# Gathered rows in fp16 halves, laid out by DMA transposes, and expert results in three planes

### What is the reference?

```python
# E, K = 12, 3; H = 256, I = 640; 2048 tokens
top_vals, top_idx = top_k(softmax(x @ Wr + br), K)
ew = softmax(top_vals)
for e in range(E):
    sel = top_idx == e                       # w_e: the mean of ew over the tokens that chose e
    h = relu(x @ w1[e] + b1[e]) @ w2[e] + b2[e]
    out = out + mask * (w_e * h)             # mask: tokens that chose e
pooled = out.mean(axis=1)                    # needs all rows of a batch
phi = sigmoid(relu(pooled @ Wp1 + bp1) @ Wp2 + bp2)
return out * (1 - (phi > 0.7) * 0.8)
```

### Which lines change?

Rows are normalised to 1024 times their value, split by GpSimd (in the second call ScalarE makes the high half) and stored as `[high 256 | low 256]` fp16, 1 KB as before. A gather brings both halves, and one DMA transpose on the SP queue lays out the block's 128 x 1024 halves as eight 128 x 128 tiles that the first layer reads. Every result goes by a plain scatter to a row of its own, in plane 0, 1 or 2 by which of its token's experts it is; three planes are read back and added. The table has three columns per unit, so that the plane is known.

```diff
+        XG = [carve(W * 2 * D, F16) for _ in range(2)]
+        XT = [carve(W * 2 * D, F16).rearrange("p (m r) -> p m r", r=P)]
...
             for e in range(E):
-                if e == E // 2:
-                    store_rows(0)
+                if e in STORE_BEFORE:
+                    store_rows(0, (STORE_BEFORE.index(e),))
...
+            def turn(f, b):
+
+                q = b % 2
+                sp.wait_ge(gathered[q], 16 * GATHERS[q] * f + 16 * (W * ((b - q) // 2) + units(b)))
+                sp.wait_ge(layer1, f * NB + b + 1)
+                sp.dma_start_transpose(XT[q][:, 0:4 * units(b), :],
+                                       XG[q][:, 0:units(b) * 2 * D]).then_inc(turned[q], 16)
...
-                    for lane in range(LANES):
-                        clear_sums(0, lane, 0, 1)
...
-                for lane, into in ((1, O2), (0, O)):
-                    sp.wait_ge(y_sent[lane], 16 * SCATTERS[lane] * (f + 1))
-                    for c in range(NC):
-                        tiles = slice(c * B, (c + 1) * B)
-                        sp.dma_start(into[:, tiles, :], sums_t[f][lane][:, tiles, :]).then_inc(sums_in[lane][c], 16)
+                for q in range(2):
+                    sp.wait_ge(y_sent[q], 16 * SCATTERS[q] * (f + 1))
+                for c in range(NC):
+                    tiles = slice(c * B, (c + 1) * B)
+                    for k in range(K):
+                        sp.dma_start(PL[k][c].rearrange("p (b d) -> p b d", b=B),
+                                     y_t[f][k][:, tiles, :]).then_inc(rows_in[k][c], 16)
...
             def gather(f, b):
 
                 q = b % 2
-                pool.wait_ge(transposed, f * NB + b + 1)
-                pool.sem_inc(pool_held, 1)
+                if f or b >= 2:
+                    pool.wait_ge(turned[q], 8 * (f * NB + b - q))
+                    pool.sem_inc(pool_held, 1)
...
-                        XG[q][:, u * D:(u + 1) * D], None, xn_dram[:, :],
+                        XG[q][:, u * 2 * D:(u + 1) * 2 * D], None, xn_dram[:, :],
...
-                    if b >= 1:
-                        pool.wait_ge(y_sent[u], 16 * (SCATTERS[u] * f + b))
-                        pool.sem_inc(pool_held, 1)
                     at = b * W + u
                     nc.gpsimd.indirect_dma_start(
-                        sums_dram[f][u][:, :],
+                        y_dram[f][:, :],
                         bass.IndirectOffsetOnAxis(ap=place[:, at:at + 1], axis=0),
-                        YO[q][:, u * D:(u + 1) * D], None, compute_op=ALU.add).then_inc(y_sent[u], 16)
+                        YO[q][:, u * D:(u + 1) * D], None).then_inc(y_sent[q], 16)
...
+            def split_rows(f):
+
+                for j in range(T // 2):
+                    tiles = XN[:, 2 * j:2 * j + 2, :]
+                    pool.wait_ge(xn_dve, 8 * f + j + 1)
+                    pool.wait_ge(xn_act, 8 * f + j + 1)
+                    if f == 0:
...
+                        nc.gpsimd.tensor_copy(XR[j][:, :, 0, :], tiles).then_inc(rows_high, 1)
+                    pool.wait_ge(rows_high, 8 * f + j + 1)
+                    nc.gpsimd.tensor_tensor(XR[j][:, :, 1, :], tiles, XR[j][:, :, 0, :],
+                                            ALU.subtract).then_inc(rows_low, 1)
...
-                def high(b, q):
-                    act.wait_ge(transposed, FREE + f * NB + b + 1)
-                    act.wait_ge(layer1, f * NB + b + 1)
-                    rows = slice(0, units(b) * P)
-                    nc.scalar.mul(XH[q][:, :, rows], TB[:, :, rows], X_SCALE).then_inc(xh_ready, 1)
...
-                        for part, src in ((0, XH), (0, XL), (1, XH)):
-                            ins = matmul(hidden(q, c)[:, rows], tiles[c][k][part], src[q][:, k, rows], n == 0, n == 5)
+                        for part, low in ((0, 0), (0, 1), (1, 0)):
+                            ins = matmul(hidden(q, c)[:, rows], tiles[c][k][part],
+                                         XT[q][:, (2 * u + low) * KC + k, :], n == 0, n == 5)
...
-                    pe.wait_ge(xl_ready, FREE + f * NB + b + 1)
+                    pe.wait_ge(turned[q], tcount(f, b, q))
...
-                        transposes(j * 2 + (u + 2), u)
                         first(j * 2 + (u + 1), 1 - u)
                         second(j * 2 + u, u)
...
-                def low(b, q):
-                    dve.wait_ge(xh_ready, f * NB + b + 1)
-                    rows = slice(0, units(b) * P)
-                    v.scalar_tensor_tensor(XL[q][:, :, rows], TB[:, :, rows], X_SCALE, XH[q][:, :, rows], ALU.mult,
-                                           ALU.subtract).then_inc(xl_ready, 1)
...
-                    v.tensor_tensor(Oc[:, c], Oc[:, c], O2c[:, c], ALU.add).then_inc(sums_added, 1)
+                    dve.wait_ge(rows_in[0][c], 16 * (f + 1))
+                    for k in (1, 2):
+                        dve.wait_ge(rows_in[k][c], 16 * (f + 1))
+                        v.tensor_tensor(PL[0][c], PL[0][c], PL[k][c], ALU.add).then_inc(sums_added, 1)
+                        dve.wait_ge(sums_added, 2 * (NC * f + c) + k)
```

More of the change, by code:

```diff
@@ L40 @@
 TOKENS = T * P
-SPARE = 2 * P
-LANES = 2
+SLOTS = K * TOKENS
 AHEAD = 4
@@ L79, in constants @@
     put("token1", P * np.arange(T)[None, :] + p[:, None] + 1)
-    put("pad_place", 1 + T * P + np.arange(NT)[None, :] % W * P + p[:, None])
+    put("pad_place", 1 + K * T * P + np.arange(NT)[None, :] * P + p[:, None])
     put("reset", (np.arange(E * T) % T != 0)[None, :])
@@ L111, in build @@
 def build(nc, x, w_qkvT, b_qkv, b_qkT, w_outT, b_out, Wr, br, w1, b1T, w2, b2, Wp1, bp1, Wp2, bp2, cst, dmask,
-          xn_dram, sums_dram, out):
+          xn_dram, y_dram, out):
     ctx = ExitStack()
@@ L203, in build @@
         YO = [carve(W * D) for _ in range(2)]
+        XT.append(carve(W * 2 * D, F16).rearrange("p (m r) -> p m r", r=P))
         temps_at = bufs_at + 288
@@ L209, in build @@
         O = XN
+        pair = 2 * D
+        XR_AT = [AHEAD * pair + j * pair if j < 2 else xn_at + (j - 2) * pair for j in range(T // 2)]
+        assert XR_AT[1] + pair <= bufs_at
+        XR = [A[:, at:at + pair].bitcast(F16).rearrange("p (i n d) -> p i n d", i=2, n=2) for at in XR_AT]
         junk = carve(SLOT, BF16, at=AR - SLOT // 2)
@@ L216, in build @@
         OHB = carve(ASSIGN * NT, F16, at=0).rearrange("p (g n a) -> p g n a", a=GROUP, n=NT)
-        O2 = A[:, bufs_at:bufs_at + T * D].rearrange("p (i d) -> p i d", i=T)
-        assert bufs_at + T * D <= xn_at
-        pooled_rows = A[0:B, 0:D]
+        chunk = B * D
+        pooled_at = bufs_at + T * D
+        assert pooled_at + D <= xn_at
+        pooled_rows = A[0:B, pooled_at:pooled_at + D]
+        rest_at = [0, chunk, 2 * chunk, xn_at + T * D]
+        assert 3 * chunk <= bufs_at and rest_at[3] + chunk <= AR
+        PL = [[A[:, at:at + chunk] for at in starts]
+              for starts in ([xn_at + c * chunk for c in range(NC)], [bufs_at + c * chunk for c in range(NC)], rest_at)]
         OHA = carve(ASSIGN * P, F16, at=xn_at).rearrange("p (g n a) -> p g n a", a=GROUP, n=P)
@@ L256, in build @@
         BEX = carve(E)
+        TF = carve(NT)
+        KF = carve(NT)
+        KN = carve(NT)
         DF = carve(ASSIGN)
@@ L307, in build @@
         xt_high = sem("xt_high")
+        rows_high = sem("rows_high")
+        rows_low = sem("rows_low")
         scaled = sem("scaled")
@@ L335, in build @@
         dve_held = sem("dve_held")
-        transposed = sem("transposed")
-        xh_ready = sem("xh_ready")
-        xl_ready = sem("xl_ready")
+        turned = [sem(f"turned{q}") for q in range(2)]
         layer1 = sem("layer1")
@@ L345, in build @@
         y_sent = [sem(f"y_sent{q}") for q in range(2)]
-        sums_in = [[sem(f"sums_in{lane}_{c}") for c in range(NC)] for lane in range(LANES)]
+        rows_in = [[sem(f"rows_in{k}_{c}") for c in range(NC)] for k in range(K)]
+        place_ready = sem("place_ready")
         ones_ready = sem("ones_ready")
@@ L355, in build @@
         zeros_ready = sem("zeros_ready")
-        sums_cleared = [sem(f"sums_cleared{f}") for f in range(2)]
         raw_ready = sem("raw_ready")
@@ L399, in build @@
         GATHERS = (NB // 2 * W, NB // 2 * W - 1)
-        SCATTERS = (NB, NB - 1)
-        CLEARS = 6
-        WARM = 17
+        SCATTERS = (NB // 2 * W, NB // 2 * W - 1)
+        WARM = 12
+        STORE_BEFORE = (7, 9, 11)
         TAIL = ((0, 2), (2, 4), (4, IC))
@@ L409, in build @@
         xn_t = xn_dram.rearrange("(i p) d -> p i d", p=P)
-        sums_t = [[s[0:TOKENS, :].rearrange("(i p) d -> p i d", p=P) for s in lanes] for lanes in sums_dram]
+        y_t = [y[0:SLOTS, :].rearrange("(k i p) d -> k p i d", k=K, p=P) for y in y_dram]
         calls = (0, 1)
@@ L440, in _, with store_rows @@
             sp.dma_start(Wp1_s[:, :, :], Wp1.rearrange("(k p) j -> p k j", p=P)).then_inc(small_in, 16)
[L441 to L446, removed]
+            def store_rows(f, groups):
```

(156 more changed lines are left out.)

33 lines of the change are left out of this document (9 added, 24 removed).

### Where does the old version spend its time?

How to read it: one execution, slowest core, us unless ns; L and a number is a source line. 1 busy time by engine, 2 the same in 40 slices (tenths; PEclk the granted TensorE clock), 3 DMA queues, 4 the chain that set the end, 5 groups by cost and what they waited for, 6 DMA issues and landing times.

```text
span 787.1 us, 21195 instructions
## 1 busy us (share of the span) xinstructions
PE 652.3 (83%) x7600; PEld 564.8 (72%) x7601; DVE 485.0 (62%) x1027; ACT 333.3 (42%) x944; POOL 372.4 (47%) x258
## 2 busy tenths in 40 slices
PE   1434777999999999769999997249999999999974
PEld 1323776998998998237888885148998999999831
DVE  6977897454454454157898988953554554454514
ACT  2977986434435444013232323036444445435400
POOL 0004176888888885211101000033888888888520
PEclk9856889999999999878999997559999999999997
DMA  9996633465665543810000002012444444444383
GB/s 298 374 374 200 202 48 49 94 131 111 131 129 112 93 74 41 233 54 2 2 0 0 0 2 98 11 57 97 70 72 73 74 67 73 73 73 70 46 218 128
DMA packets 72583, 79.79 MB, mean 101 GB/s; under 512 B 6304, under 2 KB 64928, under 8 KB 72160
## 3 DMA queue, kind: packets, MB, share of 16 engines
q0 software_dynamic: 22656, 30.95, 24.4%
q1 hardware_dynamic: 49888, 48.35, 18.9%
HBM read 48.08 MB, written 31.20 MB: 101 GB/s over the span
## 4 chain that ended last, share of the span: by engine, by line
PE 61%; DVE 13%; issue 8%; DMA 7%; ACT 7%; SPq 3%; ACTq 1%; DVEq 1%; POOL 0%; POOLq 0%
PE PS L820 57%; DMA expert_sums<-A,place 4%; PE PS L877 3%; ACT A L720 2%; DVE W L1235 2%; DMA A<-expert_sums 2%; DMA W<-w 1%; ACT A L601 1%; SPq L452 1%; ACT A L695 1%; ACT W L609 1%; ACT A L645 1%; DVE A L1591 1%; DVE A L1450 1%; DVE A L1298 1%
## 5 line engine op out<-in xcount | busy, mean ns | idle before, releaser
L820 PE MATMUL PS<-A,W 128*128 128x128 f16 (+1 forms) x3796 | 250.0, 228 | 15.3 <-DVE W L1235 9.7
L820 PEld LDWEIGHTS PS<-A,W 128*128 (+1 forms) x3796 | 241.5, 107 | 22.1 <-DVE W L1235 10.6
L529 POOL DMA_INDIRECT A<-xn_rows,token x118 | 163.5, 1386 | 180.1 <-DVE token L1414 118.8
L820 PE MATMUL PS<-W,A 128*128 (+1 forms) x1898 | 237.9, 281 | 4.8 <-issue 2.4
L547 POOL DMA_INDIRECT expert_sums<-A,place x118 | 195.7, 1659 | 73.2 <-issue 39.5
L720 ACT ACTIVATE A<-PS,b1s 128x128 f32<-128x128 f32 x600 | 161.1, 391 | 159.5 <-PE PS L820 156.7
L820 PEld LDWEIGHTS PS<-W,A 128*128 128x128 f16 (+1 forms) x1898 | 191.7, 104 | 32.1 <-issue 5.1
L1450 DVE CAST A<-A 128x1280 f16<-128x1280 f32 x58 | 51.6, 889 | 192.2 <-ACT A L720 192.2
L820 PE MATMUL PS<-A 32*128 32x128 f32 (+3 forms) x1248 | 72.2, 288 | 24.2 <-ACT A L695 21.1
L1452 DVE TENSOR_TENSOR A<-A 128x1280 f16<-128x1280 f32 x58 | 86.6, 1492 | 2.0
L820 PEld LDWEIGHTS PS<-A 32*128 32x128 f32 (+3 forms) x1248 | 57.9, 154 | 36.2 <-DVE A L1383 18.0
(11 more groups left out here) (161 smaller groups left out, 415.9 us busy)
## 6 DMA issues: line engine op xcount, KB each, us to landing
W<-w SPq DMA_DIRECT2D x24, 640.0 KB, 11.1
A<-expert_sums SPq DMA_DIRECT2D x16, 512.0 KB, 7.3
expert_sums<-zeros SPq DMA_DIRECT2D x2, 2304.0 KB, 19.8
expert_sums<-zeros SPq DMA_DIRECT2D x12, 384.0 KB
xn_rows<-A SPq DMA_DIRECT2D x8, 512.0 KB, 6.9
A<-b SPq DMA_DIRECT2D x2, 1536.0 KB, 7.8
X<-x SPq DMA_DIRECT2D x4, 512.0 KB, 6.1
out<-X SPq DMA_DIRECT2D x8, 256.0 KB, 2.6
```

The costliest lines, as they stand in the source:

```text
L529: nc.gpsimd.indirect_dma_start(XG[q][:, u * D:(u + 1) * D], None, xn_dram[:, :], bass.IndirectOffsetOnAxis(ap=token[:, at:at + 1], axis=0) ...
L820: return nc.tensor.matmul(out_, l, r, start=start, stop=stop_, skip_group_check=True)
```

### What were the times without the change?

| | us |
|---|---|
| median of three runs (785.3 to 789.82) | 788.71 |
| the profiled execution, own time | 788.94 |
| its span | 787.1 |
| PE busy | 652.3 (83%) |
| POOL (GpSimd) busy | 372.4 (47%) |
| the 236 PE transposes, busy, and idle ahead of them | 37.8, 22.0 |
| the 118 gathers, busy on POOL | 163.5 |
| the 118 adding scatters, busy on POOL | 195.7 |

### What did the forecast say?

The prediction took the PE to bind the block loops, with GpSimd full as well. Its terms, -27 - 6 + 15 + 5, made -13 us and a forecast of 775 us, 750 to 812 in 8 cases of 10.

### Did it help?

Run time went down by 1.1%.

| | before | after |
|---|---|---|
| median, us (8 runs each) | 786.65 (782.63 to 789.82) | 777.5 (774.33 to 781.39) |
| ratio, 95% interval | | 0.9891 (0.9866 to 0.9916) |
| span of the profiled execution, us | 787.1 | 775.6 |

The kernel became 9.15 us faster; the two profiled executions differ by 11.5 us. The page of the kernel after: busy time and instructions of each engine, DMA queues (packets, MB, share of 16 engines), then groups (busy, mean ns of one, idle time ahead and what ended most of it).

A forecast was written before the change was run, and what follows sets the result against it.

The forecast's parts named there:

- PE transposes out of the PE's stream: In block loops, four transposes and two copies leave: 0.43 to 0.6 us in about 52 blocks, about 27 us less.
- The 7.06 us a block: In the block loop before the change: time from one set of transposes to the next, 7.06 us.
- Scatter without addition, nothing to clear, a lighter VectorE: In the ramp and at the loops' ends: no clearing, no scatter waiting for the one before, some 6 us less.
- Longer combine: Behind the last scatter: twelve 512 KB reads instead of eight, 7 to 8 us more each call, 15 in all.
- The first DMA transpose of each call and the splitting of rows on GpSimd: Slower first transpose each call, and row splitting on GpSimd meeting VectorE in routing: 5 us more.
- The rival: In block loops: DMA transpose takes some 8 us of queue, sets period; kernel ends near 850 us; slower overall 0.30.
- The sum: Whole kernel: -27 - 6 + 15 + 5, or -13 us.

### Why was the prediction right in its sum, and where a step of it missed?

The main cause of the outcome is the block loop: from one first layer to the next the PE took 7.29 us before and 6.75 us after, and the blocks of both calls together became 30.8 us shorter. Two limits lay close together there: GpSimd with its adding scatters at 7.28 us, and the PE with its transposes at 7.12 us; the change removed both. With the plain scatter alone, put into the kernel before (a row of a sum then keeps only the last result written to it), the loops became 8.9 us shorter and the period stayed at 7.12 us. The other 22 us are the PE transposes and what hung on them. This split is counted in one order, since the change with adding scatters was not run. The measured gain is only 9.15 us because 12.7 us were lost ahead of the first block and 8 us in the two combines.

- **PE transposes out of the PE's stream, 27 us, as the PE binds.** They held the PE at 7.12 us, and without them it runs at 6.75 us; the size was somewhat high, 22 us by the runs. What a block saves is about 0.37 us, below the 0.43 to 0.6 us that were read from the timeline. But the reading that the PE binds before the change missed a step: GpSimd was seen to be full, and it was GpSimd that set the period. Two gathers, two adding scatters and their issue make 7.28 us there, and in 21 of 23 blocks the PE's queue passes its wait 0.03 us after the gather has landed. The 7.06 us a block that the forecast went by was the time of one of the shorter blocks.
- **Scatter without addition, nothing to clear, a lighter VectorE: 6 us in the ramp and at the loops' ends.** The plain scatter gave 8.9 us in the loops. That makes 30.8 us for the loops, where 27 and 6 were forecast. It came with each block and not at the ends: a scatter takes GpSimd 1.0 us instead of 1.66 us, a block then takes it 6.4 us, and the gathers have landed 0.5 to 1.9 us before the PE asks for them. The DMA engines also work less (0.23 instead of 0.45 of their time in the loop with the same PE transposes), but the gathers land no sooner after their instructions. In the changed kernel GpSimd has room: held 0.7 us longer ahead of each scatter, the kernel takes 777.8 us.
- **Longer combine, 15 us.** Measured 8 us, 3.2 and 4.8 us. The rate was about right: with twelve reads of 512 KB the last add of the second call starts 22 us after the first read is issued, where 23 us were forecast. From the first read to the end of the last add it takes 5.9 us more in the first call (22.7 instead of 16.8 us) and 6.7 us more in the second (23.2 instead of 16.5 us), where 7 to 8 us were forecast. Two gains were missed. The last scatters no longer wait for one another, so that in the second call the reads begin 5.1 us after the last block instead of 6.7 us. And the sums on the PE run chunk by chunk beside the reads, so that in the first call the gate comes 5.6 us after the last add instead of 8.0 us. That the third plane is the price was shown by leaving it out, so that each token lacks its third expert: 763.06 us.
- **The first DMA transpose of each call and the splitting of rows on GpSimd, 5 us.** This step failed. The first layer of the second call starts 184.2 us after the gate, 1.7 us sooner than before: a DMA transpose lands after 3.6 us and replaces PE transposes and two copies. The price was in the first call and had another cause, 12.7 us: the last quarter of the split rows was stored behind all weight loads, and VectorE stood 11.88 us until it had landed (at 60.84 us), since its table of marks lies over those rows. With the four stores issued among the weight loads the first layer starts at 71.97 instead of 83.65 us, and the kernel takes 767.04 us.
- **The rival, that a DMA transpose takes some 8 us of its queue and sets the period.** It didn't come: 1.23 us of the queue, 3.6 us to landing, in a period of 6.75 us.
- **The sum, -13 us.** It came near the 11.5 us between the profiled executions because misses met, and that was luck: the gain of the loops was 2 us too high, the price of the combine 7 us too high, and that of the first transposes and the row splitting 6 us too low (12.7 us lost in the first call and 1.7 us gained in the second make 11 us, where 5 were forecast).

The Trainium skill, in Advanced Engine Details and Errata under X-Bar Transpose (TRN2), says that transposing DMAs are as fast as regular ones. This trace agrees in the main: 256 KB landed after a median of 3.6 us transposed, and after 3.0 us in the plain stores of the output, of the same size.

### What carries over to other kernels?

An added wait on a DMA is priced by what stands in front of that DMA in its queue, and when its issue is moved one looks for everything that waits on it, also those that only want its memory back. Two engines can both look full, as GpSimd (60 of 60 us) and the PE (59.24 of 60 us) did before the change. Which of them sets the pace shows at the wait between them: where the product lands just as the wait ends (0.03 us here), its maker sets the pace; where it has lain ready for a while (5 us after the change), the one that waits does. Where work moves from one queue to another, the parts are timed alone: here the plain scatter by itself, in the kernel before, gave more (14 us) than the whole change with its late store (9 us).

### What did the runs show of the hardware?

VectorE and GpSimd got into each other's way in the first call. VectorE's eight normalisations of 128x256 took 2.67 us before; after, beside GpSimd's new casts and subtractions, 5.37 us. The timeline of the kernel after:

```profile
15.86 5.37 DVE L1298 TENSOR_SCALAR A<-X,rstd,nmr 128x256 f32<-128x256 f32 x8
...
16.62 0.77 POOL L579 CAST A<-A 128x512 f16<-128x512 f32 x1 [16.18 <-DVE A L1298]
...
17.48 1.15 POOL L581 TENSOR_TENSOR A<-A 128x512 f16<-128x512 f32 x1
```

The same shows in the loops of the changed kernel, where a gather takes GpSimd 1.94 us beside VectorE's subtraction of 1.49 us and 1.0 to 1.2 us elsewhere. The Trainium skill says, in SBUF — State Buffer under Who interferes with whom, that the two share a pair of ports as an exclusive lock, for VectorE's tensor_scalar in some modes, and that VectorE's operations with two SBUF inputs contend with GpSimd instructions that read SBUF. The trace agrees: the first three normalisations take 0.41 us each, and 0.69 to 1.31 us each once GpSimd's casts run, and the gather, which reads its row numbers from SBUF, is long beside the subtraction of two SBUF inputs. A delay of about this size stands ahead of the marks too (48.86 instead of 46.23 us for the step ahead of them) and was still there with the stores issued early (49.00 us).

An addition on the way to DRAM has a price in the kernel before beyond GpSimd's 1.66 instead of 1.0 us a scatter: the scatter lands 2.24 instead of 1.46 us (medians) after its instruction, the DMA engines are busy for 0.45 instead of 0.23 of their time in the loop, and the kernel takes 786.8 instead of 772.72 us.
